# Padding of the edge list moved to its front, tables and beta worked off inside the expert stages, and the middle blend's normalising and rounding given to other engines

**Profiler page.** One profiled execution on the slowest core, in us unless ns is written; L12 is line 12 of the kernel. 1 busy time (PEld: TensorE's weight loads), 2 busy tenths in 40 slices (PEclk: granted clock), 3 DMA queues, 4 the chain that ended last, 5 costly groups with the idle time before them and its releaser, 6 DMA issues. The chain is left out here.

```text
span 2459.2 us, 34360 instructions
## 1 busy us (share of the span) xinstructions
PE 1832.1 (75%) x8967; PEld 1366.3 (56%) x8967; DVE 1421.9 (58%) x4365; ACT 453.0 (18%) x1067; POOL 1077.1 (44%) x1086
## 2 busy tenths in 40 slices
PE   4387777877887877787334994699999975499960
PEld 3144444444444444444223883389999965488850
DVE  6366666666666666666653114698888847011118
ACT  2000000000000000000211342533333310123212
POOL 1577777777777777771270332000000006222223
PEclk9688988898888898789556997789999986699985
DMA  6455555555555555552332773199300012466643
GB/s 198 108 130 140 145 133 140 138 139 140 140 136 141 141 138 140 139 137 61 93 114 81 232 230 122 47 231 232 81 0 0 0 40 78 152 212 217 213 154 116
DMA packets 255958, 321.41 MB, mean 131 GB/s; under 512 B 64432, under 2 KB 207514, under 8 KB 255759
## 3 DMA queue, kind: packets, MB, share of 16 engines
q1 hardware_dynamic: 198456, 174.84, 26.4%
q0 software_dynamic: 50208, 138.59, 20.6%
q10 hardware_dynamic: 7238, 7.39, 1.0%
HBM read 217.43 MB, written 103.68 MB: 131 GB/s over the span
## 5 line engine op out<-in xcount | busy, mean ns | idle before, releaser
L511 POOL DMA_INDIRECT f_buf<-ftab,scol x806 | 798.4, 991 | 288.7 <-issue 245.3
L624 PE MATMUL ps<-f_buf,f_hot_e 128*128 128x265 f32 x1632 | 383.2, 392 | 11.8 <-DVE f_buf L778 11.8
L624 PEld LDWEIGHTS ps<-f_buf,f_hot_e 128*128 128x128 f32 x1632 | 314.6, 194 | 84.8 <-DVE f_buf L778 25.4
L908 PE MATMUL ps<-nb_parts,g_counts 128*120 128x256 bf16 x2550 | 306.8, 273 | 0.0
L908 PEld LDWEIGHTS ps<-nb_parts,g_counts 128*120 128x120 bf16 x2550 | 283.7, 133 | 1.9
L778 DVE TENSOR_TENSOR f_buf<-f_buf,ps 128x1024 f32<-128x1024 f32 x204 | 235.4, 1216 | 17.7 <-ACT ps L662 17.7
L1004 DVE TENSOR_SCALAR g_cell_hot<-nb_table,g_now 128x250 bf16<-128x250 int16 x816 | 230.4, 282 | 0.0
L594 PE MATMUL ps<-ident,f_left 128*128 128x512 f32 x204 | 139.3, 819 | 115.9 <-ACT f_left L653 115.9
L603 PE MATMUL ps<-f_diag,f_ones 128*128 128x512 f32 x204 | 152.7, 891 | 96.0 <-DVE f_diag L742 96.0
L1003 DVE TENSOR_SCALAR g_src_hot<-nb_table,g_now 128x128 bf16<-128x128 int16 x816 | 202.2, 248 | 29.1 <-PE ps L899 28.7
L1181 POOL MEMSET y_r_half<- 128x25 f32 x1 | 0.1, 121 | 424.2 <-POOLq L861 424.2
(11 more groups left out here) (453 smaller groups left out, 2583.1 us busy)
## 6 DMA issues: line engine op xcount, KB each, us to landing
y_wts<-in_L_ffn_w_dram SPq DMA_DIRECT2D x68, 512.0 KB, 4.0
xs<-zero_rows SPq DMA_DIRECT2D x33, 1032.0 KB, 16.3
x_wts<-in_L_ffn_expert_w_dram SPq DMA_DIRECT2D x84, 256.0 KB, 3.6
xs<-zero_rows SPq DMA_DIRECT2D x51, 403.1 KB, 5.1
f_buf<-ftab,scol POOLq DMA_INDIRECT x806, 2.9
y_xr<-xs SPq DMA_DIRECT2D x34, 258.0 KB, 3.8
x_xr<-xs SPq DMA_DIRECT2D x28, 258.0 KB, 3.2
f_st<-state SPq DMA_DIRECT2D x51, 132.5 KB, 2.4
```

The costliest lines, as they stand in the source:

```text
L511: nc.gpsimd.indirect_dma_start(out=buf[u][:, j, :], out_offset=None, in_=s.ftab, in_offset=bass.IndirectOffsetOnAxis(ap=s.scol[:, b * CB + ...
L624: last = nc.tensor.matmul(acc, hot_e[b.side][:, j, :], buf[b.slot][:, j, :], start=j == 0, stop=j == CB - 1)
L908: last = nc.tensor.matmul(acc[b.side], counts[b.side][:, t, :], s.parts[:, t, n, :], start=t == 0 and n == 0, stop=t == NT - 1 and n == PA ...
```

**Timings so far.**

- median of three runs: 2467.79 us (2467.55 to 2468.03)
- profiled execution, its own time: 2461.18 us
- span, first to last instruction: 2459.2 us
- mean granted TensorE clock: 0.853 of full speed
- busy: PE, DVE, ACT, POOL: 75%, 58%, 18%, 44%
- gathers of the flash stage (L511): 806, 798.4 us busy on POOL

**Computes.**

```python
x = x + _L0_gnn_ref(_layernorm(x), src, dst, W, attn_l, attn_r)
x = x + _L0_ffn_ref(_layernorm(x)[None], ...)[0]
x = x + _L1_gnn_ref(_layernorm(x), W_self, W_neigh, b, src, dst)
x = x + _L1_ffn_ref(_layernorm(x)[None], ...)[0]
```

**Modification.**

1. **The padding goes to the front.** LEAD = 10 chunks are skipped in batch 0 (six gathers), and the last batch has sixteen. The opening stage pads `dpad` on both sides and loads `s_rows` shifted by ten rows, with one DMA more; DVE zeroes the ten missing tiles of `buf[0]`.
2. **Experts1:** DVE runs `prepare_groups` after it has read the ids of tiles 0, 1 and 2, where it stood ahead of all.
3. **Blend:** `add_outputs(0)` stands ahead of `split_bias`. ACT normalises a group (five ACTIVATEs with scale and shift), rounds the whole group at once, and rounds the second part a group later. DVE takes the first remainder of a whole group and writes the third part itself. POOL also makes the shift. PE waits for the bias only at its first product.
4. **Experts2 and combine:** gamma and beta are loaded in experts2; DVE adds beta to x there, after the ids of tile 2, in five additions; POOL's five additions in the combine are gone.

```diff
+LEAD = NC - ETILES
...
-        tail = sb("tail", [1, NG * GE - E], I32)
+        tail = sb("tail", [1, LEAD * 128], I32)
...
+            nc.gpsimd.memset(s_rows[0:LEAD, 0, :], 0).then_inc(cleared, 1)
...
-            sp.dma_start(s.dpad[0:E], s.dst).then_inc(padded, 16)
-            sp.dma_start(s.dpad[E:NG * GE], tail[:]).then_inc(padded, 16)
+            sp.dma_start(s.dpad[begin:end], s.dst).then_inc(padded, 16)
+            sp.dma_start(s.dpad[0:begin], tail[:]).then_inc(padded, 16)
+            sp.dma_start(s.dpad[end:NG * GE], tail[:, 0:NG * GE - end]).then_inc(padded, 16)
...
-                    for j in range(min(CB, ETILES - b * CB)):
+                    for j in range(0 if b else LEAD, CB):
...
+            nc.vector.memset(buf[0][:, 0:LEAD, :], 0.0)
...
-            prepare = None
+            gb_in = sem("gb_in")
+            meanwhile = lambda dve: add_beta(nc, dve, s, gb_in)
         else:
             cells, numbered = sb("cells", [128, CELLS], I32), sem("numbered")
-            prepare = group_tables(nc, s, sb, cells, numbered)
+            meanwhile = group_tables(nc, s, sb, cells, numbered)
...
+            if second:
+                sp.dma_start(s.beta[:], rows(s.ins["L1_ffn_beta"], TP)).then_inc(gb_in, 16)
+                sp.dma_start(s.gamma[:], rows(s.ins["L1_ffn_gamma"], TP)).then_inc(gb_in, 16)
...
-            if prepare:
-                prepare(dve)
-            dve.wait_ge(e_consts, n_consts)
             def read_ids(t):
...
+                if isinstance(t.b, int) and t.n == ES:
+                    meanwhile(dve)
+                    dve.wait_ge(e_consts, n_consts)
...
+def add_beta(nc, dve, s, gb_in):
+
+    dve.wait_ge(gb_in, 32)
+    for b in range(NB):
+        x = s.x[:, b * BT:(b + 1) * BT, :]
+        nc.vector.tensor_tensor(x, x, bc(s.beta[:], 1, BT), ALU.add)
...
-                nc.gpsimd.tensor_tensor(s.x[:, group(b), :], s.x[:, group(b), :], bc(beta[:], 1, BT), ALU.add).then_inc(x_ready, 1)
...
-                dve.wait_ge(x_ready, b + 1)
...
+            def first_rest(b):
+                dve.wait_ge(first_cast, b + 1)
+                nc.vector.tensor_tensor(rest[b % 2][:], h[b % 2][:], s.parts[:, group(b), 0, :], ALU.subtract).then_inc(first_left, 1)
...
+            def second_rest(b):
+                dve.wait_ge(second_cast, b + 1)
+                nc.vector.tensor_tensor(s.parts[:, group(b), 2, :], rest[b % 2][:], s.parts[:, group(b), 1, :], ALU.subtract)
...
+            add_outputs(0)
+            split_bias()
+            for b in range(1, NB):
+                add_outputs(b)
+                first_rest(b - 1)
                 if b >= 2:
...
+                    second_rest(b - 2)
+            first_rest(NB - 1)
+            second_rest(NB - 2)
+            second_rest(NB - 1)
...
+            def normalise(b):
+                act.wait_ge(scales, b + 1)
+                if b >= 2:
+                    act.wait_ge(first_left, b - 1)
+                    act.wait_ge(turned, (b - 1) * BT)
+                for t in range(b * BT, (b + 1) * BT):
+                    nc.scalar.activation(h[b % 2][:, t - b * BT, :], s.x[:, t, :], ACT.Identity, scale=rstd[:, t:t + 1], bias=shift[:, t:t + 1]).then_inc(h_ready, 1)
+                act.drain()
...
             for b in range(NB):
-                at = lambda step: lambda j: step(b * BT + j)
-                in_turn(BT, [at(take), at(lambda t: round_off(0, t)), at(keep)])
-                in_turn(BT, [at(lambda t: round_off(1, t)), at(lambda t: round_off(2, t))])
+                def follow(j):
+                    keep(b * BT + j)
+                    if b == NB - 1 and j == 1:
+                        cast_second(b)
+
+                normalise(b)
+                cast_first(b)
+                if b:
+                    cast_second(b - 1)
+                in_turn(BT, [lambda j: take(b * BT + j), follow])
```

More of the change, by code:

```diff
@@ L183, in stage_open @@
         rest = E - full * 128
+        begin, end = LEAD * 128, LEAD * 128 + E
         block = ctx.enter_context(nc.Block())
@@ L435, in landed @@
         per_pass = [16 * CB * len(range(u, NBT, BUF)) for u in range(BUF)]
[L436 to L440, removed]
+        per_pass[0] -= 16 * LEAD
+        return self.q * per_pass[self.slot] + self.k * (16 * CB) + (16 * CB - (16 * LEAD if self.slot == 0 else 0))
     def by_side(self):
@@ L1869, in blend @@
         h_ready, turned, hT_ready, summed, kept = [sem(n) for n in ("h_ready", "turned", "hT_ready", "summed", "kept")]
-        cast, left = [[sem(f"{n}{k}") for k in range(PARTS)] for n in ("cast", "left")]
+        first_cast, first_left, second_cast = [sem(n) for n in ("first_cast", "first_left", "second_cast")]
+        group = lambda b: slice(b * BT, (b + 1) * BT)
         ps = s.ps
@@ L1892, in _ @@
         def _(pool):
-            def scale(b):
+            nc.gpsimd.memset(half[:], -0.5)
+            nc.gpsimd.memset(s.accT[:], 0.0)
+            pool.drain()
+            for b in range(NB):
                 pool.wait_ge(moments, b + 1)
-                nc.gpsimd.tensor_tensor(rstd[:], eps[:], half[:], ALU.pow).then_inc(scales, 1)
-            nc.gpsimd.memset(s.accT[:], 0.0)
-            for b in range(NB):
-                scale(b)
+                nc.gpsimd.tensor_tensor(rstd[:, group(b)], eps[:, group(b)], half[:, group(b)], ALU.pow)
+                pool.drain()
+                nc.gpsimd.tensor_tensor(shift[:, group(b)], nmean[:, group(b)], rstd[:, group(b)], ALU.mult).then_inc(scales, 1)
         @block.vector
@@ L1930, in add_outputs @@
                 dve.drain()
[L1931 to L1958 removed]
+                nc.vector.tensor_scalar(nmean[:, group(b)], mv[:, :, 0], -1.0, None, ALU.mult)
+                nc.vector.tensor_scalar(eps[:, group(b)], mv[:, :, 1], EPS, None, ALU.add).then_inc(moments, 1)
+                dve.drain()
+            def first_rest(b):
+                dve.wait_ge(first_cast, b + 1)
+                nc.vector.tensor_tensor(rest[b % 2][:], h[b % 2][:], s.parts[:, group(b), 0, :], ALU.subtract).then_inc(first_left, 1)
+                dve.drain()
+            def second_rest(b):
+                dve.wait_ge(second_cast, b + 1)
+                nc.vector.tensor_tensor(s.parts[:, group(b), 2, :], rest[b % 2][:], s.parts[:, group(b), 1, :], ALU.subtract)
+                dve.drain()
+            add_outputs(0)
[3 more added lines that the diff above has]
+                first_rest(b - 1)
+                if b >= 2:
+                    second_rest(b - 2)
+            first_rest(NB - 1)
+            second_rest(NB - 2)
+            second_rest(NB - 1)
         @block.tensor
@@ L1985, in _, with cast_first, cast_second @@
         def _(act):
+            def normalise(b):
[6 more added lines that the diff above has]
+                act.drain()
+            def cast_first(b):
+                nc.scalar.copy(s.parts[:, group(b), 0, :], h[b % 2][:]).then_inc(first_cast, 1)
+            def cast_second(b):
+                act.wait_ge(first_left, b + 1)
+                nc.scalar.copy(s.parts[:, group(b), 1, :], rest[b % 2][:]).then_inc(second_cast, 1)
             def take(t):
@@ L2014, in stage_experts2 @@
     m = Mixture("y_", 16, (("L1_ffn_w1", "L1_ffn_b1", 4, 2),), "L1_ffn_w2", 4, "L1_ffn_b2", 1 << 16)
-    stage_mixture(nc, s, m, True, w12)
-    combine(nc, s, m, w12)
+    with nc.sbuf_tensor("y_gamma", [TP, D], F32) as s.gamma, nc.sbuf_tensor("y_beta", [TP, D], F32) as s.beta:
+        stage_mixture(nc, s, m, True, w12)
+        combine(nc, s, m, w12)
 def program(nc, ins, out, stages=99):
```

65 lines of the change are left out of this document (20 added, 45 removed).

**Outcome.** Run time went down by 1.1%.

The changed kernel takes 2440.34 us, the median of four runs (2439.93 to 2444.22), against 2467.91 us of four runs of the kernel before beside them. The ratio is 0.9891, with an interval (95%) from 0.9874 to 0.9908. A later comparison of the same two kernels gave 0.9903 (0.9890 to 0.9917): 2437.83 and 2460.12 us. Between the medians that is 27.6 and 22.3 us, by the ratios 26.9 and 23.9. The forecast of 2442 us is 0.9895 of the kernel before.

What follows compares the result with a forecast made beforehand. No single engine was taken to bound the 2459.2 us span; each stage has its own limit. Gains of 8 + 4 + 2 + 0 + 11.5 = 25.5 us off 2467.8 gave 2442 us, range 2431 to 2455.

Steps and rivals of the forecast that it cites:

- Padding to the front: Flash stage: batch 49's 16.25 us of computing lie beside the last batch's gathers; gain 8 us, bounds 6 and 9.5.
- The 3.6 us of slack: Flash stage: ACT waits for the transfer 153.1 us in 42 batches, 3.6 us each.
- The rival that the last batch waits all the same: End of flash: computing behind batch 49 outlasts 16 gathers, so the first part gives nothing; 2450 us, chance 0.07.
- Tables after three ids: Experts1: PE stops not at turn 2 but at turn 5, held by ids 3; gain 4 us, bounds 1 and 7.5.
- The rival of the whole idle time: Experts1: turn 5 isn't held and 17.67 us less an unneeded restart come back, ten more; 2432 us, chance 0.10.
- Blend: Blend stage: 3.0 at the head, 4.0 lost in four gaps, 3.2 at the end; gain 2 us, bounds -4 and +8.
- The step that failed: Blend: chains of PE and ACT keep their time; only the four gaps between groups cost, 1.0 us each.
- The first rival: Blend stays at PE's lower clock: 7.7 us more per group, 39 in all, kernel slower at 2481 us; chance 0.02.
- The sign of being wrong: Blend: chains over 11 us were named as one of the signs that would show the forecast wrong.
- Beta in experts2: Experts2: five DVE additions, 7.5 us in all, delay the first bias 1.3 us, which is covered; 0, bounds -2 and 0.
- Combine: Combine stage: without POOL's five additions DVE is no longer slowed beside them; gain 11.5 us, bounds 9 and 12.5.
- The rival that POOL isn't what slows DVE: Combine: only the wait goes, 1.5 us, giving 2452 us; chance 0.06.

Runs made afterwards that it cites:

- tables_split: The changed kernel with the tables of experts1 in three pieces, behind the third and fourth reads of ids and the last bias; ratio 0.9830 to the kernel before.
- tables_only: The kernel before with only the tables of experts1 moved behind the third read of ids; ratios to the kernel before 0.9999 and, run again, 0.9990.
- fill_gaps: The changed kernel with 20 more small PE products behind the first two turns of groups 2 to 5 of the blend; ratio 0.9848 to the kernel before.

**Why the prediction was right, and where it wasn't.**

The total was right: 25.5 us forecast, and 27.6 and 22.3 between the medians of the two comparisons. The terms:

*Padding to the front* (8 forecast, 8.6 and 8.3 by the stage, 7.4 alone). Right by its own step: the last batch now starts 2.15 us behind its last gather and names the transfer. The 0.75 us taken off for an idle PE were not seen, nor a cost of the opening stage. The 3.6 us of slack that the prediction reads from the earlier trace rows include one wait of 30.8 us; the other 41 are 3.0 us on the mean. That bears on the lower bound and on the odds of a rival, not on the forecast. The rival that the last batch waits all the same fell.

*Tables after three ids* (4 forecast, 4.9 by the stage). Right in its mechanism: one stop before turn 5, for 12.15 us where "some 11" stood, from ids 3 that stand behind the tables; `tables_split` shows it, since without the long stretch ahead of ids 3 the stop is gone. Turn 5 came 8.5 us earlier (7.2 forecast) and the restart cost 3.7 (3.3). The rival of the whole idle time fell, since turn 5 was held. That this gain reaches the end of the program isn't shown: `tables_only` gave 0.9999 and 0.9990.

*Blend* (2 forecast, -4.8 and 0.7). Three of its steps held: the head gained 3.2 us (3.0 forecast), the end 3.8 (3.2), and the gaps lost 0.4 to 0.7 each (1.0). The step that failed is the one that took the chains of groups as they were and let only the gaps cost. The chains sum to 58.8 us in the first profile and 53.2 in the second, against 49.1: a loss of 9.7 and 4.1. What that step left out is the clock behind the gap: after 3.8 us of idleness PE works at 1.2 GHz for one to three tiles and a part of the next, and with PE kept busy through the same gap (`fill_gaps`) the chains take 8.5 us. The lower bound allowed 1.2 us a gap for it; the four chains that follow a gap are longer by 2.3 us each on the mean in the first profile and by 0.5 in the second, and the first chain has the rest. (Four gaps at 1.2 us take the sum of 2.2 to -2.6, not to the -4 that was written.) The first rival named this mechanism, but let it act through whole groups; by the granted clocks of 0.75 and 0.59 it acts through half to four fifths of a chain, an estimate that takes the clock to be at one of its two levels. The sign of being wrong that the prediction had named, chains over 11 us, was there.

The prediction also took the chains before as 9 to 10 us, where its own trace had one of 10.90, at a granted clock of 0.69. And that trace was a good one: in five other profiles of the same blend the chains sum to 49.2 to 54.4 us, in two more of the new blend to 52.5 and 53.2. So the 9.7 us are not what the new order costs; a part of them is the pattern of the clock, which differs from run to run.

*Beta in experts2* (0 forecast, -0.5 and -0.3). Right: the five additions end at 2126.16 and the first bias starts at 2126.15, 0.7 us later in the stage than before (1.3 forecast), and the stage stays within about half a microsecond.

*Combine* (11.5 forecast, 10.2 by the stage, 11.5 with beta alone). Right where DVE stood beside POOL: 4.17 to 1.49 and 6.67 to 4.21 us. The difference in the whole change is the 1.3 us at the end, where POOL's product met DVE's addition the other way round. The rival that POOL isn't what slows DVE fell.

Part of the agreement is chance. The five terms sum to 18.3 us in the first profile and 23.7 in the second, against 25.5. In the first, the 6.8 us that the blend falls short are made up for in part by padding and tables (1.4 us over their terms) and by 2.9 us of gathers, routing and other stages, which the change doesn't explain; and the profiled execution of before was 6.6 us under the median of its runs, so that the first comparison shows 27.6 us where the stages show 21.2.

Left open: whether tables moved into experts1 make the blend's clock worse. With the old blend, its length was 92.2, 94.6 and 92.2 us with the tables at the front and 98.3, 95.9 and 95.4 with them moved; with the new blend 90.9, against 97.0, 91.6 and 91.7. These are one to three profiles each, and the pattern changes from run to run; what sets it isn't shown.

**What to carry to other kernels.**

A stage in which TensorE alternates with another engine is priced wrong if its tiles are taken at the pace they had before: ask how long the gap becomes, and at which clock the next tiles run. Here it paid to fill such a gap (13.5 us) and, more, to move the other engine's work into the chain (20.7 us), where that engine had 0.8 us a tile to spare. Where work is moved behind the first waits of a pipeline, split it by the slack of each wait: here 12 us of stop at one turn came from one piece of 23.5 us, and with three pieces that stop was gone.

**What the runs showed of the hardware.**

- The granted clock behind a gap isn't the same from run to run: the same program had chains of 12.3 us in one profile (granted clock 0.59) and 10.0 and 11.0 by turns in another (0.75 and 0.69), and with PE kept busy through the gap 8.5 (1.00).
- The gathers of the flash stage, 806 indirect transfers back to back, took from 1037.1 to 1045.2 us in fourteen profiles of kernels that issue the same 806, which is half of the 16 us between the fastest and the slowest of 31 runs of the kernel before.
- A POOL product of 128x5, 0.28 to 0.39 us by itself, took 1.53 us when it began 0.02 us behind a DVE addition with two inputs in SBUF of 1.49 us. In the same stage POOL's power began 0.01 us ahead of DVE's product with gamma in four groups, and neither was held up by more than 0.04 us: 1.17 and 1.53 us (DVE's last such product took 1.49 alone). The Trainium skill, page "SBUF — State Buffer", section "Who interferes with whom", has a VectorE instruction with two SBUF inputs contend with a GpSimd one that reads SBUF, and has the order of issue, not the kind of operation, decide which of them blocks. The product here and the additions of beta before agree with that; the power doesn't.
